# Second mixture of experts: rows scattered by token and choice, inverse roots on DVE, a dense combine and a dispatch by maximum search

## The chip, the cores and the metric

The kernel runs on one core of one Trainium2 chip. The metric is device time in microseconds (us) of one execution, from the start of the program to its last store, as the median of several runs. The core has five engines that run in parallel and meet at semaphores: PE (matrix products and transposes, with its own weight loads PEld), DVE (vector), ACT (activation functions), POOL (general, here above all the issuer of indirect DMAs) and SP (issuer of plain DMAs). SBUF is the memory on the core, 128 partitions wide; PSUM is where PE writes.

## The reference

Four layers over 4096 tokens of width 256, all in float32, each followed by a residual sum and a layer norm without scale: a selective scan mixer, a mixture of 16 experts with 4 choices, an attention, and a second mixture of 16 experts with 2 choices. The change touches the last one only:

```python
logits = x_flat @ Wr + br
probs = softmax(logits)
topk_w, topk_idx = top_k(probs, 2)
topk_w = topk_w / clip(sum(topk_w), 1e-09)
h = einsum('nc,ech->neh', x_flat, W1) + b1
h = gelu(layernorm(h) * g1 + be1)             # per expert
expert_out = einsum('neh,eho->neo', h, W2) + b2
y = sum(expert_out[topk_idx] * topk_w)        # two rows for each token
x = layernorm(x + y)
```

Only the two chosen experts of a token are computed.

## The kernel before

The second mixture has three stages, one behind the other, each a block of its own: at its end all engines meet.

**Dispatch** (`dispatch`, L1103). Token `p * 32 + i` stands in partition p, column i. DVE finds each token's two best experts by reductions and comparisons over arrays of 128 x 512 (32 tokens by 16 experts), and their weights. It then counts tokens by expert. The (token, choice) pairs are sorted by expert into 80 tiles of 128 slots, so a tile belongs to one expert and some slots stay empty. A loop over the 32 columns builds one-hot arrays on DVE and ACT, and PE multiplies them into the table `slot_tok`: which token stands in each slot. `tile_exp` holds the expert of each tile, packed as words of six.

**Expert loop** (`experts1`, L2561). All engines walk over the 80 tiles in a software pipeline written out by `steps` (L433): step s does one part of tile s, another of tile s-1, and so on. The middle turns are a hardware loop of eight steps. In a step of the turn:

- POOL gathers tile s by an indirect DMA (L2598; 128 rows of 1 KB picked by `slot_tok`) and computes the inverse root of the variance of tile s-6 by a power (L2604).
- PE transposes tile s (pX, L2633), multiplies tile s-1 by the expert's W1 (pH, L2642), transposes the normalised hn of tile s-3 (pHT, L2651) and multiplies tile s-4 by W2 (pY, L2659), in this order.
- ACT copies pX to SBUF (xT, L2675) and applies scale, shift and gelu to pHT (hT, L2686).
- DVE adds the bias b1 (hb, L2707), takes mean and variance (L2709, L2711), adds the epsilon (var, L2712), normalises the tile before (hn, L2719) and adds b2 to pY (yo, L2726).
- SP stores yo (128 KB) at the tile's place in `y_d` (L2614).

The number of an expert is needed as a register. `Experts` (L660) loads one word of `tile_exp` with `value_load` in the first and in the second step of each turn (L673), on every engine that needs it. `Chain` (L33) makes an operation of DVE wait until the one before it has written its result: `step` issues one and waits, `mark` issues without a wait, `settle` waits for all that are marked. `hold` (L60) only keeps order between blocks.

**Combine** (`combine`, L1587). For each of 32 token columns POOL gathers two rows a token from `y_d`, through `slot_of` (L1655, 64 indirect DMAs). DVE multiplies each by its weight and adds it to the residual (L1753), takes mean and variance (L1767, L1771, L1774) for four columns, POOL takes the inverse root (L1662), DVE normalises (L1697), and SP stores the columns.

The first mixture has its own `dispatch0`, `experts0` and `combine0`, which stay as they are.

## Time and profile before

| what | value |
|---|---|
| median of 3 runs | 1478.41 us (1477.9 to 1479.08) |
| profiled execution, its own time | 1479.0 us |
| its span in the trace | 1477.2 us |
| busy PE, DVE, POOL, ACT over the span | 76%, 62%, 41%, 35% |
| instructions | 24170 |
| second dispatch, first operation of DVE | at 1104.88 us |
| expert loop, first gather | at 1155.40 us |
| combine, first instruction of POOL | at 1369.37 us |

The span runs from the first to the last instruction of one profiled execution; its own time is 1.8 us more, and the median of the runs is 0.6 us under that. The busy shares are means over all layers, each with its own limits, so the part of the profile that matters here is what stands between 1104.88 and the end. The combine is its last 107.8 us and has no work for PE. A timeline row gives the start of an instruction, its busy time, the engine, the line of the kernel, the operation with output and input, and in brackets how long the engine stood idle before and which engine released it.

### The profile page before, as it was taken

To read this page: it belongs to the slowest core of one execution; us is meant where nothing else is said; L and a number is where in the kernel's file an instruction comes from. 1 tells how busy PE (TensorE), PEld (TensorE's weight loads), DVE (VectorE), ACT (ScalarE), POOL (GpSimd) and SP (SyncE) were. 2 spreads that over 40 slices of the span, in tenths; PEclk is the share of its full clock that TensorE was granted. 3 is DMA by queue.
4 is the path that set the end of the run, shared out by engine and by line. 5 is a ranking of instruction groups with operands and counts; after the bars stand their busy time and mean duration, and the time that the engine had idled before them with its cause. 6 is when DMAs were issued, how large, how long until landed. Compare 5 with 4: busy or idle time off the path is not lost. (4 is left out here: it accounts for less than half of the span.)

```text
span 1477.2 us, 24170 instructions
## 1 busy us (share of the span) xinstructions
PE 1121.0 (76%) x4579; PEld 725.7 (49%) x4580; DVE 917.3 (62%) x2440; ACT 520.7 (35%) x1277; POOL 612.6 (41%) x680
## 2 busy tenths in 40 slices
PE   7999929967899999967888879855971799999000
PEld 2434318955577787744333334422650477776000
DVE  4667636747544444418666669494769577777465
ACT  3554445424555555531222210001651444444000
POOL 0000021101455555536777353063540566664675
PEclk9999968959699999989888989977985799999555
DMA  5000030145255555553444222400561233333343
GB/s 188 1 0 0 0 116 29 59 149 184 68 160 153 160 154 154 151 207 109 121 129 122 67 61 14 130 0 18 180 203 66 64 105 103 104 105 82 99 128 121
DMA packets 118329, 150.19 MB, mean 102 GB/s; under 512 B 33692, under 2 KB 101628, under 8 KB 117260
## 3 DMA queue, kind: packets, MB, share of 16 engines
q1 hardware_dynamic: 98316, 93.95, 19.7%
q0 software_dynamic: 19968, 55.73, 14.0%
q8 instruction: 17, 0.28, 0.1%
q14 instruction: 28, 0.23, 0.1%
HBM read 101.83 MB, written 47.79 MB: 101 GB/s over the span
## 5 line engine op out<-in xcount | busy, mean ns | idle before, releaser
L735 POOL DMA_INDIRECT e_xg<-x_d,slot_tok x144 | 136.4, 947 | 135.9 <-DVE e_wcol L833 99.2
L772 PE MATMUL e_pH<-R,e_xT 128*128 x576 | 151.9, 387 | 7.0 <-issue 6.2
L1359 POOL DMA_INDIRECT R<-y_d,slot_of x128 | 123.7, 967 | 60.0 <-issue 37.7
L772 PEld LDWEIGHTS e_pH<-R,e_xT 128*128 128x128 f32 x576 | 99.3, 193 | 19.1 <-issue 11.4
L2686 ACT ACTIVATE e_hT<-e_pHT,be,g 128x128 f32<-128x128 f32 x160 | 64.6, 454 | 94.6 <-PE e_pHT L2651 94.6
L838 DVE TENSOR_TENSOR e_hh<-e_sg,e_pH 128x128 f32<-128x128 f32 x144 | 41.4, 287 | 86.0 <-ACT e_sg L802 86.0
L828 DVE COPY e_xT<-e_pX 128x256 f32<-128x256 f32 x144 | 61.1, 424 | 53.4 <-PE e_pX L761 52.4
L2598 POOL DMA_INDIRECT e_xg<-x_d,e_ix x80 | 80.0, 1000 | 28.3 <-POOL e_ix L2595 16.5
L427 POOL TENSOR_TENSOR mx_y_rs<-mx_y_var,half 128x32 f32<-128x32 f32 x1 | 5.4, 5434 | 206.8 <-DVE mx_y_var L418 206.8
L2642 PE MATMUL e_pH<-R,e_xT 128*128 x320 | 85.7, 391 | 7.1 <-ACT e_xT L2675 6.8
L786 PE MATMUL e_pY<-R,e_hT 128*128 x288 | 87.7, 387 | 0.2
L2659 PE MATMUL e_pY<-R,e_hT 128*128 x320 | 85.4, 389 | 0.7 <-ACT e_hT L2686 0.6
L812 ACT ACTIVATE e_yo<-e_pY,e_wcol 128x256 f32<-128x256 f32 x144 | 68.3, 474 | 33.1 <-PE e_pY L786 17.7
L1533 PE MATMUL c_pQ<-w_qkv,c_lhs 128*128 128x512 f32 x128 | 77.9, 740 | 0.6 <-ACT c_lhs L1579 0.6
L802 ACT ACTIVATE e_sg<-e_pH 128x128 f32<-128x128 f32 x144 | 40.0, 278 | 97.3 <-PE e_pH L772 97.2
L1655 POOL DMA_INDIRECT c_yg<-y_d,c_ix x64 | 63.4, 990 | 23.3 <-issue 16.3
L238 PE MATMUL mx_pA<-x,mx_w_in 128*128 x128 | 61.7, 639 | 14.8 <-ACT mx_work L306 8.6
L2604 POOL TENSOR_TENSOR e_rs<-e_var,half 128x1 f32<-128x1 f32 x80 | 51.0, 638 | 45.6 <-DVE e_var L2712 45.0
L2182 POOL TENSOR_TENSOR R<-w_qkv,x 128x256 f32<-128x256 f32 (+1 forms) x20 | 36.0, 1837 | 73.4 <-DVEq L2360 73.4
L2642 PEld LDWEIGHTS e_pH<-R,e_xT 128*128 128x128 f32 x320 | 55.9, 195 | 14.3 <-issue 9.7
L2132 PE MATMUL at_bank<-R,ident_sb 128*128 128x256 f32 x128 | 55.9, 610 | 8.9 <-DVE R L2193 6.4
L514 PE MATMUL mx_pO<-mx_w_out,mx_xs 128*128 128x256 f32 x256 | 60.3, 392 | 1.3 <-DVE mx_xs L578 1.3
(349 smaller groups left out, 2592.2 us busy)
## 6 DMA issues: line engine op xcount, KB each, us to landing
y_d<-e_yo SPq DMA_DIRECT2D x224, 128.0 KB, 1.7
R<-in_W SPq DMA_DIRECT2D x32, 256.0 KB, 2.7
x<-in_x SPq DMA_DIRECT2D x1, 4096.0 KB, 14.2
x_d<-mx_work SPq DMA_DIRECT2D x8, 512.0 KB, 3.0
x<-x_d SPq DMA_DIRECT2D x8, 512.0 KB, 8.0
R<-in_w13T SPq DMA_DIRECT2D x1, 4096.0 KB, 17.7
R<-in_rope SPq DMA_DIRECT2D x4, 1024.0 KB, 11.6
x_d<-c_xo SPq DMA_DIRECT2D x32, 128.0 KB, 2.3
```

The source lines that it names most:

```text
L238: mm = pe.matmul(ring[n % 2][:, :], w_in[:, k, m * P:(m + 1) * P], xin[:, k, bass.ds(b * L + g * 512, 512)], start=k == 0, stop=k == KD - 1)
L735: pool.indirect_dma_start(xg[t % 8][:, :], None, T["x1_d"], bass.IndirectOffsetOnAxis(ap=T["slot_tok"][:, t:t + 1], axis=0)).then_inc(x_in ...
L772: mm = pe.matmul(pH[r][:, 0:D], xT[r][:, k, :], w, start=k == 0, stop=k == KD - 1)
L786: pe.matmul(pY[r][:, 0:D], hT[r][:, :], w, start=True, stop=True).then_inc(y_full, 1)
L812: act.activation(yo[r][:, :], pY[r][:, 0:D], ACT.Identity, scale=wcol[(q - 3) % 8][:, :]).then_inc(y_done, 1)
L1359: pool.indirect_dma_start(yg[t % RING][:, k * D:(k + 1) * D], None, T["y_d"], bass.IndirectOffsetOnAxis(ap=T["slot_of"][:, t, k:k + 1], ax ...
L1533: mm = pe.matmul(pQ[u % 2][:, :], lhs[u % 2][:, k, :], w[:, k, 0:2 * D], start=False, stop=k == KD - 1)
L1655: pool.indirect_dma_start(yg[q % 4][:, k, :], None, T["y_d"], bass.IndirectOffsetOnAxis(ap=ix[q // 4][:, q % 4, k:k + 1], axis=0)).then_in ...
L2598: pool.indirect_dma_start(xg[q][:, :], None, T["x3_d"], bass.IndirectOffsetOnAxis(ap=ix[q // 4][:, q % 4:q % 4 + 1], axis=0)).then_inc(x_i ...
L2642: mm = pe.matmul(pH[r][:, 0:D], xT[r][:, k, :], row(w1[:, :, k, :], e), start=k == 0, stop=k == KD - 1)
L2659: mm = pe.matmul(pY[r][:, 0:D], hT[r][:, k, :], row(w2[:, :, k, :], e), start=k == 0, stop=k == KD - 1)
L2686: ins = act.activation(hT[r][:, k, :], pHT[r][:, k * P:(k + 1) * P], ACT.Gelu, scale=g1[:, k, bass.ds(e, 1)], bias=be1[:, k, bass.ds(e, 1)])
```

## The change

**Dispatch.** `dispatch` becomes `dispatch1`. The two best experts are found with DVE's eight-maxima instruction, one for each token column, and a match-and-replace instruction that marks them. The weights stand in an array `comb` of 16 columns a token (zero where the expert is not chosen), which is stored as 16 more columns behind each token's row in `x3_d`. The two places of a token come from the eight-maxima instruction too. The one-hot loop is written out, with rings of eight buffers, and PE does a third product, from which `slot_dst` follows: the row of `y_d` for each slot, by choice and token, or a spare row for an empty slot. The bias b2 is split into three bf16 parts whose sum is b2.

**Expert loop.** The pipeline is nine steps deep instead of four. POOL's part is written out without a loop: the gather of tile s (272 columns now) and an indirect DMA that scatters tile s-14 to `y_d` by `slot_dst`. The inverse root moves from POOL to DVE, for four tiles at once: an integer start value and three Newton steps, half in every fourth step and half in the step after it. The weight of each row is copied out of the gathered row (wcol). The bias b2 is added by PE, as a product of three rows of ones with its three parts. ACT writes yo, scaled by wcol. PE and DVE need the expert of two distant tiles, so each has two `Experts`, the second reading the words of the turn before.

**Combine.** `combine1` loads two dense arrays of the tokens' rows in 16 DMAs of 512 KB, adds on DVE four columns at a time, takes the statistics, lets POOL compute four roots, and normalises on ACT.

The order of instructions shows it at three places. First DVE in the expert loop, second step of a turn, before: behind the aggregate of one tile (mv) and its variance stand one load of the expert word, then hn and yo of older tiles.

```order
L2711 BN_AGGR e_mv<-e_st 128x2
L50 REGISTER_ALU
L2712 TENSOR_SCALAR e_var<-e_mv 128x1
L673 ISA
L673 TENSOR_LOAD tile_exp
L673 ISA x2
L2719 TENSOR_SCALAR e_hn<-e_hb,e_mv,e_rs 128x256
L2726 REGISTER_ALU x2
L2726 ISA
L2726 TENSOR_TENSOR e_yo<-e_pY,b 128x256
```

In the same place after there are two loads, and behind them begins the second half of the root (part, rs) on 128 x 4 values.

```order
L2406 BN_AGGR e_mv<-e_st 128x2
L50 REGISTER_ALU
L674 ISA
L674 TENSOR_LOAD tile_exp
L674 ISA x3
L674 TENSOR_LOAD tile_exp
L674 ISA x2
L50 REGISTER_ALU
L2374 SCALAR_TENSOR_TENSOR e_part<-e_rs 128x4
L50 REGISTER_ALU
L2376 TENSOR_TENSOR e_part<-e_part,e_var 128x4
L50 REGISTER_ALU
```

What stood on POOL (the root) and one variance operation for each tile are gone from the row; a second load and operations of the root are in it. Next DVE from the end of that half root to the next hb, in the step's last part after:

```order
L2376 TENSOR_TENSOR e_part<-e_part,e_var 128x4
L50 REGISTER_ALU
L2377 SCALAR_TENSOR_TENSOR e_rs<-e_part,e_rs 128x4
L2418 REGISTER_ALU
L2419 REGISTER_ALU
L2421 REGISTER_ALU x2
L2421 ISA
L2421 COPY e_wcol<-e_xg 128x1
L2425 REGISTER_ALU
L2426 TENSOR_SCALAR e_hn<-e_hb,e_mv,e_rs 128x256
```

The yo of before has left DVE; the copy of the weight column (wcol) has come in, and hn is the last before the next hb. Last PE, where hn is transposed (pHT) and multiplied by W2 (pY), in a step inside the turn. Before:

```order
L2651 MATMUL e_pHT<-ident_sb,e_hn 128x128 x2
L2659 ISA
L2659 MATMUL e_pY<-R,e_hT 128x256
L2659 ISA
L2659 MATMUL e_pY<-R,e_hT 128x256
L2633 MATMUL e_pX<-ident_sb,e_xg 128x128 x2
```

After:

```order
L2316 MATMUL e_pHT<-ident_sb,e_hn 128x128 x2
L2323 REGISTER_ALU x2
L2323 ISA
L2323 MATMUL e_pY<-b,e_ones 128x256
L2325 ISA
L2325 MATMUL e_pY<-R,e_hT 128x256
L2325 ISA
L2325 MATMUL e_pY<-R,e_hT 128x256
L2296 MATMUL e_pX<-ident_sb,e_xg 128x128 x2
```

The bias product (e_pY from b and e_ones) stands ahead of the two products of hT, with register work of its own.

The diff, cut to its core:

```diff
-    def __init__(self, eng, T, n):
-        self.eng, self.words, self.n, self.loaded = eng, T["tile_exp"], n // 8, {}
+    def __init__(self, eng, T, n, ago=0):
+        self.eng, self.words, self.n, self.ago, self.loaded = eng, T["tile_exp"], n // 8, ago, {}
 
     def load(self, h, i):
-        if not isinstance(h, int) or h <= self.n:
+        h = h - self.ago
+        if not isinstance(h, int) or 0 <= h <= self.n:
             self.loaded[i] = self.eng.value_load(self.words[0:1, bass.ds(h * 2 + i, 1)], min_val=0,
...
+                tt(work[:, :, 0:E_], expo[:, :, :], bcE(wsum[:, :]), ALU.mult)
+                for t in range(NT):
+                    own.mark(dve.max(top8[:, t, :], work[:, t, :]))
+                own.settle()
+                own.step(dve.memset(top8[:, :, K:8], FAR_BELOW))
+                for t in range(NT):
+                    own.mark(dve.match_replace(left[:, t, :], top8[:, t, :], work[:, t, :], -1e30))
+                own.settle()
+                dve.tensor_tensor(mask[:, :, :], left[:, :, 0:E_], work[:, :, 0:E_], ALU.not_equal).then_inc(mask_done, 1)
...
-                def body(s, h, q, on):
-                    if on(0):
-                        if q % 4 == 0:
-                            pool.wait_ge(xT_full, s + 4)
-                            hold(pool, T)
-                            pool.tensor_copy(ix[q // 4][:, :], T["slot_tok"][:, bass.ds(s, 4)]).then_inc(ix_done, 1)
-                            pool.wait_ge(ix_done, h * 2 + q // 4 + 1)
-                            hold(pool, T)
-                        pool.indirect_dma_start(xg[q][:, :], None, T["x3_d"],
-                                                bass.IndirectOffsetOnAxis(ap=ix[q // 4][:, q % 4:q % 4 + 1], axis=0)).then_inc(x_in[q], 16)
-                    if on(6):
-
-                        t, r = s - 6, q % 2
-                        pool.wait_ge(var_done, t + 1)
-                        pool.tensor_tensor(rs[r][:, :], var[r][:, :], T["half"][:, 0:1], ALU.pow).then_inc(rs_done, 1)
-                steps(pool, n, 6, 8, body)
...
+                for s in range(n + LAG):
+                    if s < n:
+                        if s >= 8:
+                            pool.wait_ge(w_done, s - 7)
+                        pool.indirect_dma_start(xg[s % 8][:, :], None, T["x3_d"],
+                                                bass.IndirectOffsetOnAxis(ap=T["slot_tok"][:, s:s + 1], axis=0)).then_inc(x_in[s % 8], 16)
+                    if s >= LAG:
+                        t = s - LAG
+                        pool.wait_ge(y_done, t + YO + 1)
+                        pool.indirect_dma_start(T["y_d"], bass.IndirectOffsetOnAxis(ap=T["slot_dst"][:, t:t + 1], axis=0),
+                                                yo[t % YO][:, :], None).then_inc(y_stored[t % YO], 16)
...
+                        pe.wait_ge(y_done, t + YO - 1)
+                        pe.matmul(pY[r][:, 0:D], ones3[:, :], row(b2, e), start=True, stop=False)
                         for k in range(KD):
                             mm = pe.matmul(pY[r][:, 0:D], hT[r][:, k, :], row(w2[:, :, k, :], e),
-                                           start=k == 0, stop=k == KD - 1)
+                                           start=False, stop=k == KD - 1)
                         mm.then_inc(y_full, 1)
-                steps(pe, n, 4, 8, body)
+                steps(pe, n, 9, 8, body)
...
+                    if on(9):
+                        t, r = s - 9, (q - 9) % 4
+                        act.wait_ge(y_full, t + 3)
+                        if not isinstance(t, int) or t >= YO:
+                            act.wait_ge(y_stored[r], (h * 2 + (q - 9) // 4) * 16)
+                        act.activation(yo[r][:, :], pY[r % 2][:, 0:D], ACT.Identity,
+                                       scale=wcol[(q - 9) % 8][:, :]).then_inc(y_done, 1)
+                steps(act, n, 9, 8, body)
...
+                def refine(own, j):
+                    own.step(dve.scalar_tensor_tensor(out=part[j][:, :], in0=rs[j][:, :], scalar=-0.5, in1=rs[j][:, :],
+                                                      op0=ALU.mult, op1=ALU.mult))
+                    own.step(dve.tensor_tensor(part[j][:, :], part[j][:, :], var[j][:, :], ALU.mult))
+                    own.mark(dve.scalar_tensor_tensor(out=rs[j][:, :], in0=part[j][:, :], scalar=1.5, in1=rs[j][:, :],
+                                                      op0=ALU.add, op1=ALU.mult))
+
+                def root_begun(own, j):
+                    own.step(dve.tensor_scalar(var[j][:, :], mv[:, 4 * j:4 * j + 4, 1], EPS, None, ALU.add))
+                    own.step(dve.tensor_scalar(bits[j][:, :], var[j][:, :].bitcast(I32), 1, None, ALU.logical_shift_right))
+                    own.step(dve.tensor_scalar(rs[j][:, :].bitcast(I32), bits[j][:, :], -1.0, 1597463007.0, ALU.mult, ALU.add))
+                    refine(own, j)
+
+                def root_ended(own, j):
+                    own.n = 6
+                    own.settle()
+                    refine(own, j)
+                    own.settle()
+                    refine(own, j)
+                    own.close()
 
                 def body(s, h, q, on):
-                    experts.before(h, q)
+                    new.before(h, q)
+                    old.before(h, q)
                     if on(1):
-                        t, r = s - 1, (q - 1) % 2
+                        t, r = s - 1, (q - 1) % 8
                         own = Chain(dve, own_sem, t, 2)
-                        e = experts.of(q, 1)
+                        e = new.of(q, 1)
                         dve.wait_ge(h_full, t + 3)
-                        dve.wait_ge(hn_done, t + 1)
-                        dve.tensor_tensor(hb[r][:, :], pH[r][:, 0:D], row(b1, e), ALU.add).then_inc(hb_done, 1)
+                        dve.tensor_tensor(hb[r][:, :], pH[r % 2][:, 0:D], row(b1, e), ALU.add).then_inc(hb_done, 1)
                         dve.wait_ge(hb_done, t + 3)
-                        own.step(dve.bn_stats(st[r][:, :], hb[r][:, :]))
+                        own.step(dve.bn_stats(st[r % 2][:, :], hb[r][:, :]))
                         hold(dve, T)
-                        own.step(dve.bn_aggr(mv[r][:, :], st[r][:, :]))
-                        dve.tensor_scalar(var[r][:, :], mv[r][:, 1:2], EPS, None, ALU.add).then_inc(var_done, 1)
+                        own.step(dve.bn_aggr(mv[:, r, :], st[r % 2][:, :]))
                         own.close()
-                    experts.after(h, q)
-                    if on(2):
-                        t, r = s - 2, q % 2
-                        dve.wait_ge(rs_done, t + 1)
+                        if r % 4 == 3:
+                            root_begun(Chain(dve, root_sem, h * 2 + (q - 4) // 4, 12), r // 4)
+                    new.after(h, q)
+                    old.after(h, q)
+                    if on(2) and q % 4 == 1:
+                        root_ended(Chain(dve, root_sem, h * 2 + (q - 5) // 4, 12), (q - 2) % 8 // 4)
+                    if on(4):
+                        t, r = s - 4, (q - 4) % 8
+                        e = new.of(q, 4)
+                        if not isinstance(t, int) or t >= 8:
+                            dve.wait_ge(y_done, t + YO - 7)
+                        dve.wait_ge(xT_full, t + 1)
+                        hold(dve, T)
+                        dve.tensor_copy(wcol[r][:, :], xg[r][:, bass.ds(D + e, 1)]).then_inc(w_done, 1)
+                    if on(6):
+                        t, r = s - 6, (q - 6) % 8
+                        dve.wait_ge(root_sem, (h * 2 + (q - 6) // 4 + 1) * 12)
                         dve.wait_ge(hT_full, t + 1)
-                        dve.tensor_scalar(hn[r][:, :], hb[r][:, :], mv[r][:, 0:1], rs[r][:, 0:1],
+                        dve.tensor_scalar(hn[r % 2][:, :], hb[r][:, :], mv[:, r, 0:1], rs[r // 4][:, r % 4:r % 4 + 1],
                                           ALU.subtract, ALU.mult).then_inc(hn_done, 1)
-                    if on(4):
-                        t, r = s - 4, q % 2
-                        e = experts.of(q, 4)
-                        dve.wait_ge(y_full, t + 3)
-                        dve.wait_ge(y_stored[r], (h * 4 + (q - 4) // 2 + 1) * 16)
-                        dve.tensor_tensor(yo[r][:, :], pY[r][:, 0:D], row(b2, e), ALU.add).then_inc(y_done, 1)
-                steps(dve, n, 4, 8, body)
+                steps(dve, n, 6, 8, body)
...
+                for g in range(G4):
+                    t = slice(GT * g, GT * (g + 1))
+                    dve.wait_ge(y_in[g], 16 * K)
+                    own.step(dve.tensor_tensor(y[:, 0, t, :], y[:, 0, t, :], y[:, 1, t, :], ALU.add))
+                    own.step(dve.tensor_tensor(x[:, t, :], x[:, t, :], y[:, 0, t, :], ALU.add))
+                    if g > 0:
+                        shifts(g - 1)
+                    for i in range(GT):
+                        own.mark(dve.bn_stats(st[i % 2][:, :], x[:, GT * g + i, :]))
+                        own.settle()
+                        own.step(dve.bn_aggr(mv[:, GT * g + i, :], st[i % 2][:, :]))
+                    dve.tensor_scalar(var[:, t], mv[:, t, 1], EPS, None, ALU.add).then_inc(var_done, 1)
+                shifts(G4 - 1)
```

## Rows read from the trace of the kernel before

**Rows 1.** DVE timeline, steady loop step: start us, us busy, what, [idle before <-releaser].
```profile
1232.61 0.42 DVE L2707 TENSOR_TENSOR e_hb<-e_pH,b 128x256 f32<-128x256 f32 x1 [0.19 <-issue]
1233.06 0.43 DVE L2709 BATCH_NORM_STATS2 e_st<-e_hb 128x6 f32<-128x256 f32 x1
1233.64 0.18 DVE L2711 BATCH_NORM_AGGREGATE e_mv<-e_st 128x2 f32<-128x6 f32 x1 [0.15 <-DVE e_st L2709]
1233.86 0.15 DVE L2712 TENSOR_SCALAR e_var<-e_mv 128x1 f32<-128x1 f32 x1
1233.94 0.41 DVE L2719 TENSOR_SCALAR e_hn<-e_hb,e_mv,e_rs 128x256 f32<-128x256 f32 x1
1234.27 0.41 DVE L2726 TENSOR_TENSOR e_yo<-e_pY,b 128x256 f32<-128x256 f32 x1
1234.87 0.42 DVE L2707 TENSOR_TENSOR e_hb<-e_pH,b 128x256 f32<-128x256 f32 x1 [0.18 <-issue]
```

**Rows 2.** Timeline of PE, a steady step of the same loop.
```profile
1226.61 0.38 PE L2633 MATMUL e_pX<-ident_sb,e_xg 128*128 128x128 f32 x2
1226.83 1.03 PE L2642 MATMUL e_pH<-R,e_xT 128*128 x4
1227.70 0.38 PE L2651 MATMUL e_pHT<-ident_sb,e_hn 128*128 128x128 f32 x2
...
1228.78 0.38 PE L2633 MATMUL e_pX<-ident_sb,e_xg 128*128 128x128 f32 x2
```

**Rows 3.** Timeline of PE and DVE at the turn of the loop and its second step.
```profile
1217.76 0.38 PE L2633 MATMUL e_pX<-ident_sb,e_xg 128*128 128x128 f32 x2
...
1218.89 1.12 PE L2642 MATMUL e_pH<-R,e_xT 128*128 x4 [0.75 <-ACT e_xT L2675]
...
1223.83 0.15 DVE L2712 TENSOR_SCALAR e_var<-e_mv 128x1 f32<-128x1 f32 x1
...
1224.77 0.41 DVE L2719 TENSOR_SCALAR e_hn<-e_hb,e_mv,e_rs 128x256 f32<-128x256 f32 x1 [0.79 <-POOL e_rs L2604]
...
1238.99 1.12 PE L2642 MATMUL e_pH<-R,e_xT 128*128 x4 [0.77 <-ACT e_xT L2675]
```

**Rows 4.** Timeline of POOL, one gather of the combine.
```profile
1375.51 0.97 POOL L1655 DMA_INDIRECT c_yg<-y_d,c_ix  x1 [0.30 <-issue]
```

**Rows 5.** Timeline of DVE and POOL where the second dispatch, expert loop and combine begin.
```profile
1104.88 0.69 DVE L1172 TENSOR_TENSOR logits<-logits,route_b 128x512 f32<-128x512 f32 x1 [6.41 <-PEq L2861]
1105.60 0.69 DVE L1180 TENSOR_REDUCE d_top<-logits 128x32 f32<-128x512 f32 x1
...
1155.40 1.07 POOL L2598 DMA_INDIRECT e_xg<-x_d,e_ix  x1 [0.85 <-POOL e_ix L2595]
...
1369.37 0.19 POOL L1650 COPY c_ix<-slot_of 128x8 int32<-128x8 int32 x1 [6.98 <-PEq L1632]
```

**Rows 6.** Timeline of DVE, search of the first dispatch, which this change leaves alone.
```profile
322.54 2.67 DVE L969 MAX8 d_top<-d_work 128x8 f32<-128x20 f32 x32
...
325.51 0.09 DVE L973 MATCH_VALUE_LOAD d_left<-d_top,d_work 128x8 f32 x1
...
330.38 0.69 DVE L975 TENSOR_TENSOR d_mask<-d_left,d_work 128x512 f16<-128x512 f32 x1
```

**Rows 7.** DMA issues: out<-in, queue, count, KB each, us from issue to landing.
```profile
x<-in_x SPq DMA_DIRECT2D x1, 4096.0 KB, 14.2
x_d<-mx_work SPq DMA_DIRECT2D x8, 512.0 KB, 3.0
...
x_d<-d_comb SPq DMA_DIRECT2D x1, 256.0 KB, 18.6
```

**Rows 8.** Timeline of DVE, first hb of the expert loop.
```profile
1162.37 0.42 DVE L2707 TENSOR_TENSOR e_hb<-e_pH,b 128x256 f32<-128x256 f32 x1 [8.79 <-PE e_pH L2642]
```

**Rows 9.** Timeline of POOL, last root of the combine.
```profile
1470.27 1.03 POOL L1662 TENSOR_TENSOR c_rs<-c_var,half 128x4 f32<-128x4 f32 x1 [4.34 <-DVE c_var L1774]
```

**Rows 10.** Windows: stretch, busy us (instructions) of each engine, granted PE clock, DMA share, GB/s.
```profile
690.00:700.00 10.00, 6.09 (x15) 2.45 (x15) 8.60 (x23) 1.89 (x5) 7.86 (x9) 0.83 0.35 105
```

687 lines of the change are left out of this document (219 added, 468 removed).

## The prediction

> **What bounds the kernel now.** I read the busy shares by engine first, then the stretches of time, then the instructions in order of time inside the three stretches that the change touches. In the second expert loop DVE and PE walk together. A DVE step goes from one hb addition to the next in 2.26 us (1232.61 to 1234.87), and nothing in it waits for another engine; only its own results and register work lie between the operations [rows 1]. A PE step without a wait takes 2.17 us from transpose to transpose (1226.61 to 1228.78), of which 1.08 us are the transpose of hn and the second product [rows 2]. Both are equally near the bound, so neither has room. Eight steps with the turn of the loop take 20.1 us (1218.89 to 1238.99), 2.0 more than eight times 2.26 [rows 3]. The reader should see why. In the second step of each turn DVE loads a register with the expert numbers from memory. There var starts at 1223.83 and hn at 1224.77, where 0.08 us lie between them in a step without the load [rows 1, 3]; the row names POOL as the releaser, but POOL computed this tile's root one step earlier, so the load is what is left: 0.86 us. On PE the same load, with the turn, puts 1.13 us between transpose and product (1217.76 to 1218.89) [rows 3] where 0.22 us are usual [rows 2]. The combine behind the loop is bound by POOL: an indirect DMA every 1.28 us (0.97 busy, 0.30 to the next) [rows 4], 64 of them. The three stretches are: dispatch 1104.88 to 1155.40, 50.5 us; expert loop from its first gather at 1155.40 to the first instruction of the combine at 1369.37, 214.0 us; combine from there to 1477.2, 107.8 us [rows 5].
>
> **Dispatch.** Operations over 512 elements cost 0.69 and start 0.72 apart [rows 5]. Removed on DVE: 11 of these in the search, 4 for the weights, 4 for the positions (19 x 0.72 = 13.7), a copy (0.5), the comparison with all 80 tiles and its sum (two and a half times as many elements, about 3.0), and 1.8 us of word building and fills that move behind the one-hot loop or beside the exponential: 19.0. Added: the search by MAX8, 2.67 for 32, the replacement, 4.87 for 32 with their loads (325.51 to 330.38) [rows 6], the maximum over the places, priced like the first (2.6), three operations of 0.72 and 0.6 of small ones: 12.9. Net 6 less. The one-hot loop loses its turns and gets three matmuls for two, and seven small operations follow it; I take gain and loss as equal, within 3. The index copy before the first gather goes, and with it 0.85 of waiting [rows 5]. Dispatch: 7 less (bounds 2 and 11), so the first gather moves to 1148.4. The weights' store, 18.6 us to landing in the first dispatch [rows 7], is issued some 16 us into a stretch of 43 and needs 35: hidden, with 8 to spare. If POOL's split of b2 delayed it by more, the block's end would wait for it.
>
> **Expert loop.** POOL loses its root and gets a scatter for each tile. At the gather's price [rows 4] both are 2 x 1.28 = 2.56 us a tile. PE gets a bias matmul with three rows of bf16; an f32 product over the same 256 columns is about 0.43 us (1.08 less 0.22 for the transposes, halved) [rows 2], so the price lies between 0 and 0.43. I take a quarter of it, 0.11, since the operands are half as wide and the weights only three rows: PE step 2.29. ACT takes over the output and stays under both.
>
> DVE decides. A light step is hb 0.45, statistics 0.58, then by the rows 0.30 from the aggregate to hn with one small operation between. The copy of the weight column takes that one's place with two more register instructions, for which I add 0.2. From hn to the next hb I keep the 0.60 between yo and hb [rows 1], whose register work stays. That is 2.13. Six root operations fall on each of two neighbouring steps in four. Each waits for the last; aggregate to variance, settled in the same way, is 0.22 apart [rows 1], so 6 x 0.22 = 1.3 and a heavy step is 3.43. The Trainium skill (VectorE: DVE Perf Modes, The TRN2 errata) gives 58 cycles plus the elements for such an operation, 0.065 us; by that the roots would cost 13 us in the whole loop and not 42. The trace disagrees with it for a settled chain. And DVE and PE now each load two words where they loaded one, twice a turn. I take the second load at the first's 0.86; bounds 0 and 0.94. The Trainium skill (DMA: Bandwidth & Descriptors, Latency and other measured facts) has about 0.6 us as the floor of such a load, by which the turn would be 1 us shorter.
>
> Now the coupling. PE does the hn transpose of step s only when DVE finished hn in step s-1, and DVE's hb of step s needs PE's product of the same step, which PE issues ahead of that transpose. So PE is at most one step ahead. Behind a heavy step the first light step costs 2.1, but the second waits for PE, and the pair takes 4.9 instead of 4.26. A turn of eight: two pairs 9.8, four heavy steps 13.7, PE's two loads in the first step delay hb by 1.7, DVE's two in the second cost 1.7: 27 us against 20.1, or 3.37 a tile. POOL with 2.56 is hidden and would decide only if a scatter took over 2.1 us.
>
> In time from the first gather: first hb at +7.0 as before (1162.37 against 1155.40) [rows 8]. Fifteen steps lead to step 16: three at 2.2, two with roots at 3.0, two at 2.1, and eight that are a turn without its branch, 26.6. That is 43, so +50. Eight turns of 27: +266. Step 80 with loads and roots 5.1, step 81 3.9: +275. Seven steps of draining have neither pX nor pH on PE, 1.3 each: +284. Last output 0.5, scatter 1.3, landing up to 3.0 as for a 512 KB store [rows 7], the change of block 1.5: +290. Before: +214. Loss 76 us, of which 55 is the pace and the rest the deeper pipe, nine steps instead of four.
>
> **Combine.** 64 gathers go. 16 dense loads of 512 KB; 4 MB land in 14.2 us [rows 7], so 8 MB need about 28 and groups of 1 MB come every 3.6 us. DVE does per group of four tokens two additions over 1024 elements (at most twice 0.69, I take 1.25 each), four statistics with aggregate (0.58 + 0.22), a variance and a shift: 6.1 us. Eight groups: 49; first group landed 5 after the block began; behind the last, root 1.03 [rows 9], shift 0.2, four normalisations on ACT at the 0.5 of a DVE one, 2.0, store and landing 3.2: 6. Sum 60 against 107.8: 48 less (bounds 40 and 53). DVE is the bound here, not the transfers.
>
> **Sum.** 1148.4 + 290 + 60 = 1498.4 end of span against 1477.2, 21 more. The profiled execution took 1479.0, 1.8 over its span; the median of the runs is 0.6 under it. 1498.4 + 1.8 - 0.6 = 1500.
>
> **Rivals.**
> Clock. In the stretch from 690 to 700 PE was busy for 6.09 of 10 us and was granted 0.83 of its clock, so it stood at the lower level, 1.2 GHz, for a third of it [rows 10]. Each new turn leaves PE standing 2.8 us behind the loads in the second step. If half-clock work falls into the following light steps, each turn gains 1.7 us: 8 x 1.7 = 14, 1514. Against: heavy steps have room for slower PE.
> Second load nearly free: a turn of 25.4 and less in the two unrolled ends, 17 less in all: 1483.
> Faster: DVE runs back to back with roots at the 0.08 us that unsettled neighbours show (variance to hn) [rows 1]. Then 24 x 0.14 x 8 = 27 us come off the turns, 1473. This is near what the cycles of the Trainium skill (VectorE: DVE Perf Modes, The TRN2 errata) would make of it. It decides from a root operation under 0.12 us. Against: each operation reads the last one's result. With the whole lag used and PE the bound (2.6 a tile) it would be 1437; against that stands DVE's sum of 25 us a turn even without coupling.
> Scatter: if it took 2.5 us, POOL needs 3.78 a tile, 80 x 0.4 = 32 more: 1532. For: no scatter is in the trace. Against: the same 128 descriptors as a gather.
> The change does not do what it says: dense loads held to the rate of the gathers' bytes would make DVE wait, 15 more at most: 1515.
>
> **Chances.** Forecast with 1490 to 1507: 0.43. Clock 0.17. Second load free 0.12. Cheap roots 0.12, PE bound 0.06. Scatter 0.06, slow loads 0.04. The forecast reaches to the clock case above and to the cheap roots below: 1468 to 1516 leaves out PE bound, the scatter and the far ends, about 0.2. A measurement of this kernel tells 0.2%, 3 us, from no change. Faster by more: 0.06 and most of 0.12, 0.16. Within: 0.08. Slower: 0.76.
>
> **What would show it.** In the profile after: hb to hb 3.4 us in two neighbouring steps of four; six 128x4 operations 0.22 apart; two gaps of 1.7 us a turn on DVE; 27 us per eight tiles; PE busy under 80% in the loop; combine 60 us with DVE near full. I am wrong if a turn takes under 25 us, if POOL has no idle time in the loop, or if the combine exceeds 75 us.

## The result and the profile after

The changed kernel takes 1499.25 us in the median of 4 runs (1497.49 to 1500.74), the kernel before in the same session 1478.62 (1477.9 to 1479.08). The ratio is 1.0139, with a 95% interval of 1.0122 to 1.0157: slower by 20.6 us. The forecast was 1500. The profiled execution took 1497.49 us, 1.8 under that median, so the end of the span moves by 18.5 us only (table below).

The page of the kernel after, its first lines and three of the costliest groups:

```profile
span 1495.7 us, 24019 instructions
...
PE 1156.6 (77%) x4693; PEld 738.5 (49%) x4694; DVE 907.1 (61%) x2646; ACT 560.8 (37%) x1389; POOL 575.6 (38%) x593
...
L2272 POOL DMA_INDIRECT e_xg<-x_d,slot_tok x80 | 77.3, 967 | 128.2 <-DVE e_wcol L2421 86.5
...
L2316 PE MATMUL e_pHT<-ident_sb,e_hn 128*128 128x128 f32 x160 | 34.0, 295 | 42.6 <-DVE e_hn L2426 34.4
...
L2402 DVE TENSOR_TENSOR e_hb<-e_pH,b 128x256 f32<-128x256 f32 x80 | 34.0, 425 | 50.8 <-PE e_pH L2306 49.1
```

Two of these groups tell on each other. PE stood 42.6 us ahead of its hn transposes, 34.4 of them until DVE had written hn; DVE stood 50.8 us ahead of its hb additions, 49.1 until PE had delivered pH. POOL stood 128.2 us ahead of its gathers, 86.5 of them for DVE. So POOL had room, and the two engines of the loop waited for each other.

The three stretches begin at these rows (timelines of DVE, POOL and SP; they answer to [rows 5]):

```profile
1102.28 0.69 DVE L1174 TENSOR_TENSOR d_lg<-logits,route_b 128x512 f32<-128x512 f32 x1 [5.71 <-PEq L2633]
...
1144.64 1.07 POOL L2272 DMA_INDIRECT e_xg<-x_d,slot_tok  x1 [34.70 <-SPq L2262]
...
1432.68 0.97 POOL L2277 DMA_INDIRECT y_d<-e_yo,slot_dst  x1 [0.66 <-ACT e_yo L2361]
1440.64 0.37 SPq L2449 DMA_DIRECT2D R<-y_d  x1
```

| stretch | before | after | change | forecast |
|---|---|---|---|---|
| start of the dispatch | 1104.88 | 1102.28 | -2.6 | none |
| dispatch to first gather | 50.5 | 42.4 | -8.2 | -7 |
| expert loop to the combine's first instruction | 214.0 | 296.0 | +82.0 | +76 |
| combine to the end | 107.8 | 55.1 | -52.7 | -48 |
| end of span | 1477.2 | 1495.7 | +18.5 | +21 |

The first row is no effect of the change that could be told from chance: in the twelve kernels of the experiments, which are alike up to there, the dispatch begins anywhere between 1101.24 and 1106.44, and the 1104.88 of before lies inside. Of the 82.0 us in the loop, 56.6 stand in the eight turns (216.6 against 160.0, from the 16th hb to the last), 6.2 ahead of them, and 19.2 behind the last hb (28.4 against 9.1).

DVE in the loop, two heavy steps and the two light ones behind them (start, busy, operation, [idle before]; answers to [rows 1, 3]):

```profile
1222.82 0.42 DVE L2402 TENSOR_TENSOR e_hb<-e_pH,b 128x256 f32<-128x256 f32 x1 [1.92 <-PE e_pH L2306]
...
1223.86 0.18 DVE L2406 BATCH_NORM_AGGREGATE e_mv<-e_st 128x2 f32<-128x6 f32 x1
1224.07 0.17 DVE L2381 TENSOR_SCALAR e_var<-e_mv 128x4 f32<-128x4 f32 x1
1224.28 0.17 DVE L2382 TENSOR_SCALAR e_bits<-e_var 128x4 int32<-128x4 int32 x1
...
1226.05 0.42 DVE L2402 TENSOR_TENSOR e_hb<-e_pH,b 128x256 f32<-128x256 f32 x1
...
1227.08 0.18 DVE L2406 BATCH_NORM_AGGREGATE e_mv<-e_st 128x2 f32<-128x6 f32 x1
1228.82 0.16 DVE L2374 SCALAR_TENSOR_TENSOR e_part<-e_rs 128x4 f32<-128x4 f32 x1 [1.56 <-issue]
...
1230.48 0.41 DVE L2426 TENSOR_SCALAR e_hn<-e_hb,e_mv,e_rs 128x256 f32<-128x256 f32 x1
1230.85 0.42 DVE L2402 TENSOR_TENSOR e_hb<-e_pH,b 128x256 f32<-128x256 f32 x1
...
1234.03 0.42 DVE L2402 TENSOR_TENSOR e_hb<-e_pH,b 128x256 f32<-128x256 f32 x1 [0.90 <-PE e_pH L2306]
...
1236.67 0.42 DVE L2402 TENSOR_TENSOR e_hb<-e_pH,b 128x256 f32<-128x256 f32 x1 [0.62 <-PE e_pH L2306]
```

The pieces of the forecast can be seen here, and one that was placed otherwise. Root operations start 0.20 to 0.21 apart. Behind mv at 1227.08 stand the two register loads, 1.56 us idle. The step that begins at 1222.82 takes 3.23, the next with loads 4.80. Then hb at 1234.03 waits for PE, 3.18 behind the hb before it, and the next one, 0.62 idle, comes after 2.64: DVE waits in both light steps, 0.90 us in the first. The same steps come back 27.15 us later.

PE at the same place (answers to [rows 2]):

```profile
1230.95 0.44 PE L2316 MATMUL e_pHT<-ident_sb,e_hn 128*128 128x128 f32 x2 [1.88 <-DVE e_hn L2426]
...
1232.55 0.38 PE L2296 MATMUL e_pX<-ident_sb,e_xg 128*128 128x128 f32 x2
1232.77 1.03 PE L2306 MATMUL e_pH<-R,e_xT 128*128 x4
1233.64 0.38 PE L2316 MATMUL e_pHT<-ident_sb,e_hn 128*128 128x128 f32 x2
1233.95 0.28 PE L2323 MATMUL e_pY<-b,e_ones 3*128 x1
1234.16 1.13 PE L2325 MATMUL e_pY<-R,e_hT 128*128 x4
1235.13 0.38 PE L2296 MATMUL e_pX<-ident_sb,e_xg 128*128 128x128 f32 x2
```

It stood 1.88 us until hn was there. From pX to pX it then takes 2.58 us (1232.55 to 1235.13), 0.41 more than before: 0.21 from the start of the bias product (1233.95) to the next one's, 0.31 from the transposes to it where 0.22 lay ahead of the product of hT before, and 0.97 from that product to pX instead of 0.86. The product of hT before, in the step of [rows 2]:

```profile
1227.92 1.03 PE L2659 MATMUL e_pY<-R,e_hT 128*128 x4
```

The combine, the additions of two groups of four columns on DVE:

```profile
1451.52 1.22 DVE L2468 TENSOR_TENSOR R<-R 128x1024 f32<-128x1024 f32 x1
1452.77 1.23 DVE L2469 TENSOR_TENSOR x<-x,R 128x1024 f32<-128x1024 f32 x1
...
1456.90 1.22 DVE L2468 TENSOR_TENSOR R<-R 128x1024 f32<-128x1024 f32 x1
```

A group takes 5.38 us (1451.52 to 1456.90), the additions 1.25 each.

### The profile page after: what moved, and what is told of

Same layout as the page of the kernel before. It is cut to its first block and busy times, and to the rows that moved or that the text cites. A ratio compares the mean times of both kernels' runs of the same rounds, so it can differ in the third digit from the quotient of the medians.

```text
span 1495.7 us, 24019 instructions
## 1 busy us (share of the span) xinstructions
PE 1156.6 (77%) x4693; PEld 738.5 (49%) x4694; DVE 907.1 (61%) x2646; ACT 560.8 (37%) x1389; POOL 575.6 (38%) x593
## 5 line engine op out<-in xcount | busy, mean ns | idle before, releaser
L736 POOL DMA_INDIRECT e_xg<-x_d,slot_tok x144 | 136.3, 947 | 136.1 <-DVE e_wcol L834 99.3
L2272 POOL DMA_INDIRECT e_xg<-x_d,slot_tok x80 | 77.3, 967 | 128.2 <-DVE e_wcol L2421 86.5
L2277 POOL DMA_INDIRECT y_d<-e_yo,slot_dst x80 | 79.0, 987 | 39.1 <-issue 20.6
L2325 PE MATMUL e_pY<-R,e_hT 128*128 x320 | 93.3, 415 | 0.0
L2361 ACT ACTIVATE e_yo<-e_pY,e_wcol 128x256 f32<-128x256 f32 x80 | 37.9, 474 | 136.0 <-PE e_pY L2325 135.9
L787 PE MATMUL e_pY<-R,e_hT 128*128 x288 | 87.6, 387 | 0.2
L813 ACT ACTIVATE e_yo<-e_pY,e_wcol 128x256 f32<-128x256 f32 x144 | 68.2, 473 | 33.7 <-PE e_pY L787 17.9
L2316 PE MATMUL e_pHT<-ident_sb,e_hn 128*128 128x128 f32 x160 | 34.0, 295 | 42.6 <-DVE e_hn L2426 34.4
L2402 DVE TENSOR_TENSOR e_hb<-e_pH,b 128x256 f32<-128x256 f32 x80 | 34.0, 425 | 50.8 <-PE e_pH L2306 49.1
```

Of the source, the lines that this page charges most:

```text
L736: pool.indirect_dma_start(xg[t % 8][:, :], None, T["x1_d"], bass.IndirectOffsetOnAxis(ap=T["slot_tok"][:, t:t + 1], axis=0)).then_inc(x_in ...
L787: pe.matmul(pY[r][:, 0:D], hT[r][:, :], w, start=True, stop=True).then_inc(y_full, 1)
L813: act.activation(yo[r][:, :], pY[r][:, 0:D], ACT.Identity, scale=wcol[(q - 3) % 8][:, :]).then_inc(y_done, 1)
L2272: pool.indirect_dma_start(xg[s % 8][:, :], None, T["x3_d"], bass.IndirectOffsetOnAxis(ap=T["slot_tok"][:, s:s + 1], axis=0)).then_inc(x_in ...
L2277: pool.indirect_dma_start(T["y_d"], bass.IndirectOffsetOnAxis(ap=T["slot_dst"][:, t:t + 1], axis=0), yo[t % YO][:, :], None).then_inc(y_st ...
L2325: mm = pe.matmul(pY[r][:, 0:D], hT[r][:, k, :], row(w2[:, :, k, :], e), start=False, stop=k == KD - 1)
```

## The experiments

Twelve kernels ran, each beside the kernel before; the ratios are to its time in the same session. "A turn" is the time from the hb of a turn's first step to that of the next, read from DVE's timeline; in most kernels it repeats to about 0.3 us in all turns but the last, which is 0.3 to 0.9 us shorter, while the first hb of the loop stood between 1150.6 and 1155.8 us in the runs, though nothing ahead of it was changed. So turns decide, and times confirm. Turns of the kernel after: 27.11 to 27.26 us, the last 26.50.

### DVE without its unused pair of words

```diff
-                new, old = Experts(dve, T, n), Experts(dve, T, n, 1)
+                new = Experts(dve, T, n)
...
-                    old.before(h, q)
...
-                    old.after(h, q)
```

> The changed kernel, with DVE's second pair of expert-word loads taken out (DVE never uses the words of the turn before; output unchanged). In the changed kernel DVE stands from mv at 1254.23 to the first root operation at 1255.96 in the second step of a turn, 1.73 us for two loads. Theory: these loads lie on the path, since PE's hn transpose of that step waits for DVE (1.88 us idle). Then a turn of 8 tiles goes from 27.15 to about 26.35 us, the whole to about 1491. Rival: PE's own two loads in the same step end only some 0.3 us before DVE's hn is there, so they take over as the wait: a turn of 26.85, the whole 1496. Rival two: a second load costs nothing beside the first: 27.15, 1499.

Measured: 1489.31 us (ratio 1.0077, 1.0049 to 1.0105), a turn of 26.4. The step with the load went from 4.80 to 4.08: one load was 0.72 us on the path. The first theory holds, and both rivals fall. DVE never reads these words, so 6 us in the eight turns alone were a leftover; the two ratios differ by 0.6%, 9 us. The load in the first step costs nothing on DVE in this kernel, where it waits for PE there.

### Roots on POOL

```diff
+                    if s >= 8 and s % 4 == 0 and (s - 8) // 4 < n // 4:
+                        g = (s - 8) // 4
+                        pool.wait_ge(var_done, g + 1)
+                        pool.tensor_tensor(rs[g % 2][:, :], var[g % 2][:, :], T["half"][:, 0:4], ALU.pow).then_inc(rs_done, 1)
...
-                            root_begun(Chain(dve, root_sem, h * 2 + (q - 4) // 4, 12), r // 4)
+                            dve.tensor_scalar(var[r // 4][:, :], mv[:, r - 3:r + 1, 1], EPS, None, ALU.add).then_inc(var_done, 1)
```

> The changed kernel with the inverse root of four tiles given back to POOL as one power over 128x4 (output unchanged up to rounding), so that DVE keeps one variance operation for four tiles and loses eleven. Theory: the four heavy DVE steps of a turn (3.1 to 3.2 us each without loads) shrink to 2.1, PE with 2.58 us a step and its loads becomes the bound: a turn of 23.3 instead of 27.15 us, the whole about 1463. Rival: POOL becomes the bound. A gather and a scatter take 2.56 us a tile, and a power of 128x4 took 1.0 to 1.9 us in the combine: a turn of 22.5 to 24.3, at the upper end 1471. Rival two: the roots are not what holds the loop, the second load and the bias product are: under 5 us gained, 1495.

Measured: 1463.47 us (0.9922, 0.9896 to 0.9947), a turn of 24.1. With the roots back on POOL the change as a whole becomes 0.8% faster than before. DVE and PE in steady steps:

```profile
1223.27 0.38 PE L2301 MATMUL e_pX<-ident_sb,e_xg 128*128 128x128 f32 x2
...
1225.84 0.38 PE L2301 MATMUL e_pX<-ident_sb,e_xg 128*128 128x128 f32 x2
...
1224.74 0.42 DVE L2407 TENSOR_TENSOR e_hb<-e_pH,b 128x256 f32<-128x256 f32 x1 [0.84 <-PE e_pH L2311]
...
1227.38 0.42 DVE L2407 TENSOR_TENSOR e_hb<-e_pH,b 128x256 f32<-128x256 f32 x1 [0.63 <-PE e_pH L2311]
```

PE goes from pX to pX in 2.57 us without a wait, and DVE waits for it in about six of a turn's eight steps: PE is the bound, as the theory had it. The turn is 0.8 longer than forecast. The stretch up to the hb of the first step, with PE's loads, takes 4.25, the second step, with DVE's, 3.7, and 0.6 of the difference stands in the step behind them, which takes 3.2 instead of 2.6.

### Without the bias product

```diff
-                        pe.matmul(pY[r][:, 0:D], ones3[:, :], row(b2, e), start=True, stop=False)
```

> The changed kernel without PE's product for the bias b2: the output lacks b2. In the changed kernel a PE step without waits takes 2.58 us (1232.55 to 1235.13), where it took 2.17. Theory: DVE's chain from hn over PE to the next hb holds the light steps, so each of the two light pairs of a turn gets about 0.8 us shorter and the step with PE's loads 0.4: a turn of 24.8 to 25.2, the whole about 1477 to 1480. Rival: DVE alone sets the pace, the product is hidden: under 5 us gained, 1495.

Measured: 1497.95 us (1.0148, 1.0128 to 1.0169), turns of 27.9, 26.3, 28.1, 26.5 and so on in alternation. The time is the rival's, but its reason isn't. Granted clock of PE in stretches of 2 us (columns: PE, PEld, DVE, ACT, POOL busy, clock, DMA share, GB/s), and PE there:

```profile
1258.00:1260.00 2.00, 0.74 (x3) 0.54 (x4) 1.55 (x6) 0.00 (x0) 0.93 (x1) 0.93 0.00 0
1260.00:1262.00 2.00, 2.00 (x7) 1.52 (x7) 0.82 (x4) 0.23 (x1) 1.39 (x3) 0.50 0.33 92
1262.00:1264.00 2.00, 2.00 (x9) 1.67 (x9) 0.22 (x1) 1.38 (x4) 1.60 (x2) 0.72 0.44 97
...
1259.26 0.44 PE L2316 MATMUL e_pHT<-ident_sb,e_hn 128*128 128x128 f32 x2 [2.04 <-DVE e_hn L2425]
1259.67 2.06 PE L2324 MATMUL e_pY<-R,e_hT 128*128 x4
1261.52 0.63 PE L2296 MATMUL e_pX<-ident_sb,e_xg 128*128 128x128 f32 x2
```

PE stood 2.04 us until hn came, and behind it the clock was 0.50, 1.2 GHz: the product of hT took 2.06 us instead of 1.13. In turns without such a fall the gain is there (26.3 to 26.5 against 27.1); in every second turn (four of eight) it is paid back. The length of the wait doesn't tell these turns apart. One turn earlier the same wait was as long, and the clock stayed:

```profile
1232.99 0.44 PE L2316 MATMUL e_pHT<-ident_sb,e_hn 128*128 128x128 f32 x2 [2.08 <-DVE e_hn L2425]
...
1234.00:1236.00 2.00, 2.00 (x13) 1.72 (x12) 0.86 (x4) 1.43 (x4) 1.61 (x2) 1.00 0.42 135
```

Why it falls in one turn and not in the next stays open. The next experiment tests whether the clock is what hides the product's gain.

### Without the bias product and without DVE's unused pair

> The changed kernel with both DVE's unused pair of word loads and PE's bias product left out (the output lacks b2). Without the product alone, turns alternated between 26.3 to 26.5 and 28.0 us: in every second one PE's granted clock fell to 0.50 behind a wait of 2.04 us. Theory: the product was not hidden, its gain of some 0.8 us a turn was eaten by the lower clock. With one load less on DVE that wait is 1.3 us, the clock stays at 1.00 and a turn takes 25.6 us each time: the whole about 1481 against 1489 with the product. Rival: the product is hidden whatever the clock does: 26.4 a turn, 1488.

Measured: 1481.59 us (1.0034, 1.0020 to 1.0048), turns of 25.5 to 25.8, the clock 1.00 in every stretch from 1200 to 1350 us. PE's longest wait was 1.5 us now. Against the kernel with one pair of words and the product (26.4) that is 0.7 us a turn: the product had cost this all along, and the theory holds. What hid its gain was the clock, not other work. That the shorter wait is what kept the clock up is argued, not shown; the next kernel speaks against so simple a rule.

### One step of slack for PE

```diff
-    HB, YO, LAG = 8, 4, 14
+    HB, YO, LAG, HN = 8, 4, 15, 4
...
-                    if on(7):
-                        t, r = s - 7, (q - 7) % 2
+                    if on(8):
+                        t, r = s - 8, q % 2
...
-                    if on(9):
-                        t, r = s - 9, (q - 9) % 2
-                        e = old.of(q, 1)
+                    if on(10):
+                        t, r = s - 10, q % 2
+                        e = old.of(q, 2)
```

> The changed kernel with the hn transpose and everything behind it one step later in the pipeline (ten steps deep) and four hn buffers instead of two; output unchanged. It takes away that PE may only be one step ahead of DVE. Theory: coupling costs the difference between the sum of DVE's own work in a turn (four heavy steps 12.7, four light 8.5, loads 3.2: 24.4 us) and the 27.15 measured: a turn of about 24.6, the whole about 1481 with one more step of draining. Rival: the two engines already overlap as far as their sums allow, PE's 8 x 2.58 with loads being 23.3 and DVE's the bound with register work not counted: a turn over 26.5, the whole 1495 to 1500.

Measured: 1477.08 us (1.0000, 0.9987 to 1.0013), turns of 24.3 to 25.0, mostly 24.5. DVE behind a heavy step:

```profile
1223.76 0.41 DVE L2426 TENSOR_SCALAR e_hn<-e_hb,e_mv,e_rs 128x256 f32<-128x256 f32 x1
1224.12 0.42 DVE L2402 TENSOR_TENSOR e_hb<-e_pH,b 128x256 f32<-128x256 f32 x1
...
1225.96 0.44 DVE L2426 TENSOR_SCALAR e_hn<-e_hb,e_mv,e_rs 128x256 f32<-128x256 f32 x1
1226.32 0.40 DVE L2402 TENSOR_TENSOR e_hb<-e_pH,b 128x256 f32<-128x256 f32 x1
...
1227.91 0.41 DVE L2426 TENSOR_SCALAR e_hn<-e_hb,e_mv,e_rs 128x256 f32<-128x256 f32 x1
1228.28 0.42 DVE L2402 TENSOR_TENSOR e_hb<-e_pH,b 128x256 f32<-128x256 f32 x1
```

From hb to hb it takes 2.20 and 1.96 us and waits for nothing. Two steps that took 5.8 take 4.2. So 2.65 us of each turn of the changed kernel were coupling, not work: with one more step in the pipeline and two more hn buffers the loss of the whole change is gone.

PE's clock fell here too, in three of the eight turns, each time behind a wait of 1.65 to 1.67 us for hn, as in this stretch of 2 us (columns as above):

```profile
1250.00:1252.00 2.00, 2.00 (x8) 1.63 (x7) 1.53 (x5) 1.44 (x4) 1.70 (x2) 0.57 0.44 135
```

Two of the three turns are the longest of the loop, 24.7 and 25.0. PE is not the bound in them, and the fall costs little.

### Roots on POOL, one word at a time

PE keeps the words of the turn before in registers instead of loading them again:

```diff
+        if not isinstance(h, int) or h >= 1:
+            self.eng.reg_mov(old, new)
+            self.older[i] = value(old)
+        if not isinstance(h, int) or h <= self.n:
+            self.eng.reg_load(new, self.words[0:1, bass.ds(h * 2 + i, 1)])
```

> The kernel with the roots on POOL, and beside it one word load at a time instead of two: DVE drops its unused pair, PE keeps the words of the turn before in registers by copying (output unchanged). With the roots on POOL alone a turn took 24.12 us; PE had 1.68 us more than its 2.58 in the first step and DVE 1.1 us more in the second. Theory: both loads are on the path and shrink to one, which would allow 22.6, but POOL then binds: 8 x 2.56 for gather and scatter and 2 x 1.2 for the powers, 22.9 us a turn, the whole about 1452. Rival: the second load on PE costs nothing, as a first turn's gap of 1.13 before and 1.42 now suggests: 23.3, the whole 1456. Rival two: the register copies cost what the load did: no change, 1463.

Measured: 1452.01 us (0.9807, 0.9782 to 0.9833), a turn of 22.5 to 22.7. POOL, over a power:

```profile
1237.93 0.97 POOL L2295 DMA_INDIRECT e_xg<-x_d,slot_tok  x1 [0.30 <-issue]
1238.93 1.04 POOL L2300 TENSOR_TENSOR e_rs<-e_var,half 128x4 f32<-128x4 f32 x1
1240.17 1.04 POOL L2304 DMA_INDIRECT y_d<-e_yo,slot_dst  x1 [0.20 <-issue]
1241.52 0.97 POOL L2295 DMA_INDIRECT e_xg<-x_d,slot_tok  x1 [0.30 <-issue]
1242.80 1.01 POOL L2304 DMA_INDIRECT y_d<-e_yo,slot_dst  x1 [0.31 <-issue]
```

In the loop it was never idle for more than 0.3 us at a time, so POOL is the bound, as the theory says. PE and DVE alone would have allowed nearly the same turn, 22.6 by the theory; the kernel without scatters below tells the two apart. POOL's sum was put 0.3 too high: a power follows the gather without a gap and puts in 1.0 us, not 1.2.

### The same with slack

> All three together: roots on POOL, one word load at a time, and hn with four buffers and PE's hn transpose one step later (output unchanged). Theory: POOL binds with 22.9 us a turn whatever PE and DVE do, so slack adds nothing but one more step of draining: 1452 to 1455, the same as without it within 3 us. Rival: the coupling still costs in the steps behind the loads, and POOL can catch up: 22.0 a turn, 1445.

Measured: 1447.75 us (0.9779, 0.9755 to 0.9804), a first turn of 20.7 and then 22.7 to 23.6. What the engines wait for has turned round. PE:

```profile
1219.80 0.44 PE L2323 MATMUL e_pX<-ident_sb,e_xg 128*128 128x128 f32 x2 [0.85 <-DMA e_xg<-x_d,slot_tok]
```

It now waits for a gather to land (0.85 us here), and POOL again never stands for more than 0.3 us. The theory holds for the turns behind the first: slack adds nothing once POOL binds. The time is 4 us under the theory's range and above the rival's 1445. From the first hb to the 16th it takes 33.2 us instead of 36.7, and the first turn is 1.8 shorter, while POOL is still ahead; the later turns are up to 0.9 longer and give back 2.1 of this. The theory had neither.

### Roots on POOL, no bias product

> Roots on POOL, and PE's bias product left out: the output lacks b2. With the roots on DVE leaving the product out gained 1.3 us of 1499. Theory: with the roots gone PE is the bound and the product is no longer hidden, but only until POOL's 22.9 us a turn binds: a turn of 22.9 to 23.2 instead of 24.12, and about 2 us of draining, the whole 1451 to 1455. Rival: POOL has room left and PE's 0.41 us a step come off in full: 20.9 a turn, 1435. Rival two: as with the roots on DVE, less work on PE lowers its clock in some turns and nothing is gained: 1463.

Measured: 1459.03 us (0.9860, 0.9829 to 0.9891), a turn of 23.3 instead of 24.1, the clock at 1.00. PE's 0.41 a step, 3.3 a turn, came off by 0.8 only. The turn is 0.1 above the theory's range, the time 4 us. POOL is near the bound but not on it all the time: twice a turn it still waits 0.6 us for DVE's weight copy, and the two steps with their double loads took 4.1 and 3.7 us. Neither rival holds.

### Roots on DVE, slack, one word at a time

> Roots on DVE as in the changed kernel, with the slack and one word load at a time (output unchanged). With slack a turn took 24.48, DVE being the bound. Theory: DVE's sum decides and both second loads leave it, 2 x 0.77: a turn of 23.0 to 23.4, the whole about 1465. Rival: only the load in the second step counts, the first step waits for PE anyway: 23.8, 1470.

Measured: 1462.77 us (0.9869, 0.9841 to 0.9898), a turn of 23.2. DVE's own sum decides, as in the theory. The changed kernel with its Newton roots can thus be 1% faster than before.

### Plain stores instead of scatters

```diff
+            @block.sync
+            def _(sp):
+                for t in range(n):
+                    sp.wait_ge(y_done, t + YO + 1)
+                    sp.dma_start(T["y_d"][t * P:(t + 1) * P, :], yo[t % YO][:, :]).then_inc(y_stored[t % YO], 16)
```

> The fastest version so far (roots on POOL, one word at a time, slack), with POOL's scatter replaced by a plain store of 128 KB a tile from SP to the tile's own place: the combine then reads rows that were not written there, so the output is not the reference's. Theory: POOL binds that version with 22.9 us a turn; without scatters it has 12.6, PE binds with 8 x 2.58 and one load: 21.7 a turn, and the 8 us from the last scatter's start to the combine's first load shrink to about 4: the whole about 1434. Rival: it is not POOL but PE and the loads that hold 22.8: a turn of 22.6 or more, 1443. Rival two: the stores are as slow to land: 1438.

Measured: 1424.15 us (0.9643, 0.9618 to 0.9667), a turn of 20.6. Busy time in the loop, columns as above, and the combine's first load:

```profile
1225.00:1250.00 25.00, 25.00 (x128) 19.24 (x127) 15.00 (x50) 14.23 (x39) 11.76 (x12) 1.00 0.37 107
...
1371.04 1.29 SPq L2473 DMA_DIRECT2D R<-y_d  x3
```

PE is busy for 25.00 of 25 us. A turn is 8 x 2.57: PE's word load costs nothing when PE is never waiting, which the theory had counted as 1.1; with that and the end of the loop the time is 10 us under the forecast. POOL was the bound of the version with roots on POOL, one word and slack, and its scatters cost that version 2.2 us a turn. And from the start of the last store (1368.86) to the combine's first load pass 2.2 us, where with scatters it is 8.0 (1432.68 to 1440.64 above, and 8.0 to 8.1 in the eleven other kernels that scatter). A scatter's data had landed after 2.4 us in the median; what the other 5.6 are is open.

### Roots split between POOL and DVE, and more output buffers

One group of four tiles in a turn has its root on POOL, the other on DVE; then eight yo buffers instead of four.

> The fastest version so far with the roots split: of two groups of four tiles in a turn one goes through POOL's power, one through DVE's Newton steps (output unchanged). Theory: POOL's sum in a turn falls from 22.9 to 21.7 us, DVE's rises to about 20.5 and stays below; PE has 21.6: a turn of 21.9, the whole about 1440. Rival: DVE's two heavy steps of 3.2 hold up PE more than the slack of one step covers: 22.8, no gain, 1448. Rival two: ACT's wait for a scatter to land, since only four buffers hold the output, becomes the bound: 22.5.

> The same with eight output buffers instead of four, so that ACT needn't wait until the scatter of four tiles before has landed (in the version with POOL's roots that wait ended ACT's idle time ahead of nearly every output, 1.1 to 2.4 us). Theory: the wait is on PE's path by way of ACT: 0.3 to 0.8 us a turn less than with four buffers, the whole 1435 to 1438. Rival: POOL's own pace sets those landings, more buffers change nothing: within 2 us.

Measured: 1442.47 us (0.9763, 0.9737 to 0.9789) and 1439.03 us (0.9741, 0.9710 to 0.9773). Turns 20.6 to 22.7 in both, alike to 0.1 us, 21.4 in the mean where the theory had 21.9. POOL again never stands for more than 0.3 us. From the first hb to the last the split takes 208.2 us, the version before it 214.4, so it gains 6 us there. The buffers change no turn, and this rival holds for the loop. The 3 us between the two times, where it had allowed 2, are mostly where the loop began (first hb at 1154.0 and 1151.7). The second is the fastest kernel with the reference's output here: 2.6% faster than before.

## Why the prediction was right, and where it was not

The sign, the size and the split into a lost loop and a won combine came out as forecast. So did most of the mechanism: DVE with PE one step behind, heavy steps in pairs, two register loads. Where DVE waits, what a PE step costs and how long the end of the loop takes came out otherwise. The time of a turn, 27 forecast and 27.15 measured, is better than its terms. By the steps of the prediction:

- **What bounds before.** The reading that DVE and PE are equally near the bound held: with less work on DVE PE became the bound (roots on POOL), with slack DVE was it again.
- **Dispatch.** 8.2 less against 7, in the bounds. That it began 2.6 us earlier was not in the sum, and it is inside the spread of its start in kernels that are alike up to there (1101.24 to 1106.44). No run isolates the gain of 8.2 by its parts.
- **Bias product.** Mis-sized. I took 0.11 us from bounds of 0 to 0.43; it is 0.41, at the upper end. The PE step was 2.58, not 2.29.
- **Heavy step.** 3.1 to 3.2 us instead of 3.43. A settled operation over 128 x 4 costs 0.20, not 0.22, and from hn to the next hb it takes 0.37 (1230.48 to 1230.85) instead of the 0.60 I kept from before. The light step was right in its sum, 2.20 and 1.96 where DVE waits for nothing and 2.13 forecast, but by two errors against each other: the same 0.37 instead of 0.60, and 0.81 and 0.57 from the aggregate to hn instead of 0.50. The rival of cheap roots needed a root operation under 0.12 us and is refuted by the 0.20. The prediction took 0.065 us from the table of the Trainium skill (VectorE: DVE Perf Modes, The TRN2 errata). Behind the table the same section says that this row comes out too low for a single operation, and that the fixed part measured about 150 cycles, not 58; by that it is 0.16 us, as an estimate. The trace agrees with this second figure: each root operation is busy for 0.16 to 0.17 us, and the next begins 0.20 to 0.21 after it, since it waits for the result.
- **Coupling.** Right in kind and shown by the slack, but misplaced and mis-sized. The first light step was to cost 2.1 us and only the second to wait for PE. In fact DVE waits in both (0.90 and 0.62 us), the steps take 3.18 and 2.64, and a pair 5.8 us, not 4.9: once hn of the heavy step is there, PE has to do its transposes, the bias product, the second product, and the transposes and the first product of a newer tile before DVE gets its next pH, 3.1 us (1230.95 to 1234.03). PE's step, priced 0.29 too low, is 0.6 of the 0.9 in a pair.
- **Loads.** 1.3 us on PE's side and 1.6 on DVE's where I had 1.7 each. Taking one away on DVE gave 0.72. The Trainium skill (DMA: Bandwidth & Descriptors, Latency and other measured facts) has about 0.6 us as the floor of such a load; 0.72 is nearer to that than the 0.86 I took from the row. The rival of a second load for nothing is refuted.
- **Sum of a turn.** Pairs 1.7 us too short, heavy steps 1.0 and loads 0.5 too long: the errors cancel. This is luck in the numbers, not in the mechanism.
- **Ends of the loop.** The 16th hb came 51.1 us after the first gather (forecast 50). From the last hb to the combine it took 28.4 us instead of 24. Half of the difference is that the block ended 8.0 us after the last scatter began and not 5.8; the rest stands ahead of that scatter, 20.4 us instead of about 18. There PE waited 2.15 us at 1415.43 and had its clock at 0.50 from about 1418 to 1425, which may be part of it; no run tests this. The scatter itself costs POOL what a gather does, 1.28 to 1.30.
- **Combine.** 55.1 against 60. A group takes 5.38 instead of 6.1; statistics and aggregate take 0.68 from one to the next, not 0.80. DVE is the bound, as said: 40.4 of the 55.1 us busy, and the loads are ahead.
- **Clock.** Refuted for this kernel's turns: 1.00 in all of them, 0.50 only ahead of them (some 10 us from 1165) and behind. But the mechanism is real, and one product less on PE was enough to set it off.
- **What I said would show it.** PE was to be busy under 80% in the loop; it was 81% (21.92 of 27.15 us). Two gaps of 1.7 us on DVE: 1.9 and 1.6.

Not foreseen was that the loss has several cures. A turn grew by 7.05 us. Counting from the changed kernel, roots off DVE give 3.0 us of it back, slack alone gives 2.65, the unused load 0.75. They overlap, since each lets PE and DVE run closer. The combine's gain is read from rows only; no run takes it apart.

## What to carry to other kernels

Two engines that hand tiles to each other with one step between them, as here, wait in every step that is longer on one of them than on the other, even if their sums would fit. Before work is bunched (a root for four tiles at once), give the consumer as many buffers and steps as the bunch is long, or count the pair of steps, not the mean. And when work that is taken away gains nothing, look at the granted clock of each turn before calling it hidden.

## What the runs showed of the hardware

- PE's granted clock fell to 0.50, 1.2 GHz, in every second turn of the kernel without the bias product, behind waits of 1.86 to 2.08 us, and stayed at 1.00 behind waits of 2.04 to 2.08 us in the turns between. With slack it fell in three of eight turns behind waits of 1.65 to 1.67 us. In the turns of the changed kernel waits of 1.84 to 1.88 us did not bring it down. So the length of one wait doesn't decide it; what does is open.
- A product of three bf16 rows with 256 columns costs a PE step 0.41 us, about as much as an f32 product of 128 rows, of which only 0.21 stand between its start and the next one's.
- A loop in which POOL scatters at the end is left 8.0 us after the last scatter starts, with a plain store 2.2 us after the last store starts.
- A register load costs 0.72 us where an engine is late, and nothing on a PE that is never waiting.
